# New job lists for the engines of a transformer layer over 16 batches

## The diff under test

All five job lists are new; the jobs and their instructions are the same. S of heads 12 to 15 and PV of heads 10 to 15 stand in the iteration after that of the batch's other heads (before, only PV of head 15 did), and so does the end of the GELU: up 3, tanh 3, and gelu and high of quarters 1 to 3 now stand with the offset -2. M of heads 0 to 3 stands in the iteration of its own batch and no longer in the one before, and the M jobs have other jobs between them in other places. In the run function a task of the prologue is now recognized by kind and number whatever its offset.

```diff
 PE_ORDER = [
-    ("S", 0, 0), ("M", 4, 0), ("S", 1, 0), ("PV", 15, -1), ("downA", 0, -2), ("down", 0, -2), ("~dnT", 0, 0),
-    ("~dnT", 1, 0), ("M", 5, 0), ("S", 2, 0), ("~dnT", 2, 0), ("xT", 0, 1), ("OT", 0, -1), ("PV", 0, 0),
-    ("M", 6, 0), ("D", 0, 1), ("S", 3, 0), ("OT", 1, -1), ("~dnT", 3, 0), ("M", 7, 0), ("D", 1, 1),
-    ("PV", 1, 0), ("PV", 2, 0), ("OT", 3, -1), ("B", 1, 0), ("S", 4, 0), ("~upB", 0, 0), ("~upB", 1, 0),
-    ("OT", 2, -1), ("~wo", 0, 0), ("KT", 0, 1), ("cT", 0, 1), ("~wo", 1, 0), ("M", 8, 0), ("PV", 3, 0),
-    ("S", 5, 0), ("projA", 0, -1), ("S", 6, 0), ("M", 9, 0), ("~n", 0, 0), ("PV", 4, 0), ("~wo", 2, 0),
-    ("~wo", 3, 0), ("Qr", 0, 1), ("M", 10, 0), ("PV", 5, 0), ("S", 7, 0), ("Qc", 0, 1), ("PV", 6, 0),
-    ("M", 11, 0), ("proj", 0, -1), ("B", 2, 0), ("~n", 1, 0), ("~wo", 4, 0), ("Qr", 1, 1), ("M", 12, 0),
-    ("PV", 7, 0), ("~wo", 5, 0), ("S", 8, 0), ("Qc", 1, 1), ("S", 9, 0), ("M", 13, 0), ("~n", 2, 0),
-    ("x2T", 0, -1), ("Qr", 2, 1), ("~wo", 6, 0), ("~wo", 7, 0), ("S", 10, 0), ("M", 14, 0), ("PV", 8, 0),
-    ("S", 11, 0), ("PV", 9, 0), ("M", 15, 0), ("up", 0, -1), ("PV", 10, 0), ("Qc", 2, 1), ("up", 1, -1),
-    ("PV", 11, 0), ("Qr", 3, 1), ("B", 3, 0), ("up", 2, -1), ("~dnB", 0, 0), ("S", 12, 0), ("M", 0, 1),
-    ("S", 13, 0), ("up", 3, -1), ("M", 1, 1), ("~n", 3, 0), ("M", 2, 1), ("Qc", 3, 1), ("M", 3, 1),
-    ("S", 14, 0), ("PV", 12, 0), ("S", 15, 0), ("PV", 13, 0), ("~mT", 3, 0), ("B", 0, 1), ("PV", 14, 0),
-    ("~mB", 3, 0), ("~dnB", 1, 0),
+    ("Qr", 3, 0), ("M", 0, 0), ("S", 12, -1), ("up", 3, -2), ("~dnT", 0, 0), ("M", 1, 0), ("~dnT", 1, 0),
+    ("PV", 10, -1), ("PV", 11, -1), ("M", 2, 0), ("S", 13, -1), ("M", 3, 0), ("S", 14, -1), ("~dnT", 2, 0),
+    ("PV", 12, -1), ("Qc", 3, 0), ("B", 0, 0), ("PV", 13, -1), ("~dnT", 3, 0), ("S", 15, -1), ("M", 4, 0),
+    ("S", 0, 0), ("PV", 14, -1), ("M", 5, 0), ("downA", 0, -2), ("M", 6, 0), ("down", 0, -2), ("xT", 0, 1),
+    ("PV", 15, -1), ("S", 1, 0), ("OT", 0, -1), ("M", 7, 0), ("~upB", 0, 0), ("~upB", 1, 0), ("D", 0, 1),
+    ("S", 2, 0), ("PV", 0, 0), ("~wo", 0, 0), ("OT", 1, -1), ("B", 1, 0), ("D", 1, 1), ("S", 3, 0),
+    ("OT", 3, -1), ("~wo", 1, 0), ("PV", 1, 0), ("S", 4, 0), ("PV", 2, 0), ("M", 8, 0), ("~n", 0, 0),
+    ("OT", 2, -1), ("S", 5, 0), ("M", 9, 0), ("~wo", 2, 0), ("KT", 0, 1), ("cT", 0, 1), ("~wo", 3, 0),
+    ("PV", 3, 0), ("projA", 0, -1), ("~n", 1, 0), ("~wo", 4, 0), ("M", 10, 0), ("~wo", 5, 0), ("S", 6, 0),
+    ("~n", 2, 0), ("Qr", 0, 1), ("~wo", 6, 0), ("M", 11, 0), ("proj", 0, -1), ("Qc", 0, 1), ("~wo", 7, 0),
+    ("PV", 4, 0), ("S", 7, 0), ("PV", 5, 0), ("B", 2, 0), ("Qr", 1, 1), ("S", 8, 0), ("M", 12, 0),
+    ("x2T", 0, -1), ("PV", 6, 0), ("Qc", 1, 1), ("S", 9, 0), ("PV", 7, 0), ("up", 0, -1), ("Qr", 2, 1),
+    ("S", 10, 0), ("up", 1, -1), ("M", 13, 0), ("~dnB", 0, 0), ("S", 11, 0), ("PV", 8, 0), ("M", 14, 0),
+    ("~n", 3, 0), ("up", 2, -1), ("M", 15, 0), ("~mT", 3, 0), ("~mB", 3, 0), ("PV", 9, 0), ("Qc", 2, 1),
+    ("B", 3, 0), ("~dnB", 1, 0),
 ]
 ACT_ORDER = [
...
-    ("exp", 9, 0), ("~wo", 6, 0), ("hi", 9, 0), ("x2T", 0, -1), ("Qr", 2, 1), ("exp", 10, 0), ("rhi", 1, 1),
-    ("hi", 10, 0), ("exp", 11, 0), ("hi", 11, 0), ("up", 0, -1), ("~wo", 7, 0), ("Qc", 2, 1), ("rhi", 2, 1),
-    ("up", 1, -1), ("tanh", 0, -1), ("shift", 3, 0), ("up", 2, -1), ("~dnB", 0, 0), ("exp", 12, 0),
-    ("high", 0, -1), ("tanh", 1, -1), ("up", 3, -1), ("tanh", 2, -1), ("high", 1, -1), ("hi", 12, 0),
-    ("exp", 13, 0), ("tanh", 3, -1), ("~n", 3, 0), ("hi", 13, 0), ("Qr", 3, 1), ("high", 2, -1),
-    ("high", 3, -1), ("Qc", 3, 1), ("exp", 14, 0), ("hi", 14, 0), ("exp", 15, 0), ("~dnB", 1, 0), ("hi", 15, 0),
-    ("shift", 0, 1), ("rhi", 3, 1),
+    ("~dnT", 0, 0), ("Qc", 2, 0), ("exp", 13, -1), ("high", 1, -2), ("tanh", 3, -2), ("~dnT", 1, 0),
+    ("hi", 13, -1), ("exp", 14, -1), ("high", 2, -2), ("hi", 14, -1), ("shift", 0, 0), ("~dnT", 2, 0),
+    ("high", 3, -2), ("Qr", 3, 0), ("~dnT", 3, 0), ("exp", 15, -1), ("Qc", 3, 0), ("rhi", 2, 0), ("hi", 15, -1),
+    ("~upB", 0, 0), ("xT", 0, 1), ("exp", 0, 0), ("hi", 0, 0), ("exp", 1, 0), ("OT", 0, -1), ("hi", 1, 0),
...
+    ("rhi", 0, 1), ("exp", 8, 0), ("x2T", 0, -1), ("Qr", 1, 1), ("hi", 8, 0), ("Qc", 1, 1), ("exp", 9, 0),
+    ("hi", 9, 0), ("~wo", 7, 0), ("up", 0, -1), ("Qr", 2, 1), ("exp", 10, 0), ("tanh", 0, -1), ("up", 1, -1),
+    ("~dnB", 0, 0), ("hi", 10, 0), ("exp", 11, 0), ("~n", 3, 0), ("up", 2, -1), ("~dnB", 1, 0), ("hi", 11, 0),
+    ("shift", 3, 0), ("rhi", 1, 1), ("tanh", 1, -1), ("tanh", 2, -1), ("exp", 12, 0), ("high", 0, -1),
+    ("up", 3, -1), ("hi", 12, 0),
 ]
 DVE_ORDER = [
-    ("ln1", 0, 1), ("max", 4, 0), ("lo", 0, 0), ("Qc", 3, 0), ("ln1x", 0, 1), ("norm", 3, -1), ("down", 0, -2),
-    ("max", 5, 0), ("lo", 1, 0), ("max", 6, 0), ("OT", 0, -1), ("lo", 2, 0), ("max", 7, 0), ("OT", 1, -1),
-    ("bias", 1, 0), ("scale", 0, 1), ("~blocks", 1, 0), ("OT", 3, -1), ("scale", 1, 1), ("lo", 3, 0),
...
-    ("~values", 2, 0), ("max", 13, 0), ("lo", 9, 0), ("x2T", 0, -1), ("max", 14, 0), ("Qc", 1, 1),
-    ("lo", 10, 0), ("max", 15, 0), ("lo", 11, 0), ("bias", 3, 0), ("~values", 3, 0), ("poly", 0, -1),
-    ("norm", 2, 0), ("gelu", 0, -1), ("Qc", 2, 1), ("poly", 1, -1), ("poly", 2, -1), ("max", 0, 1),
-    ("gelu", 1, -1), ("max", 1, 1), ("poly", 3, -1), ("gelu", 2, -1), ("max", 2, 1), ("gelu", 3, -1),
-    ("lo", 12, 0), ("lo", 13, 0), ("max", 3, 1), ("bias", 0, 1), ("lo", 14, 0), ("~nscale", 0, 0),
-    ("lo", 15, 0),
+    ("gelu", 1, -2), ("gelu", 2, -2), ("max", 1, 0), ("norm", 2, -1), ("poly", 3, -2), ("max", 2, 0),
+    ("lo", 12, -1), ("Qc", 2, 0), ("max", 3, 0), ("bias", 0, 0), ("lo", 13, -1), ("gelu", 3, -2),
+    ("lo", 14, -1), ("ln1", 0, 1), ("max", 4, 0), ("Qc", 3, 0), ("max", 5, 0), ("ln1x", 0, 1),
+    ("~blocks", 1, 0), ("lo", 15, -1), ("max", 6, 0), ("down", 0, -2), ("~scaled", 2, 0), ("norm", 3, -1),
+    ("lo", 0, 0), ("max", 7, 0), ("OT", 0, -1), ("~scaled", 3, 0), ("bias", 1, 0), ("lo", 1, 0), ("OT", 1, -1),
+    ("~signs", 2, 0), ("lo", 2, 0), ("scale", 0, 1), ("OT", 3, -1), ("lo", 3, 0), ("max", 8, 0),
...
+    ("lo", 7, 0), ("x2T", 0, -1), ("max", 12, 0), ("~values", 3, 0), ("Qc", 1, 1), ("lo", 8, 0), ("norm", 1, 0),
+    ("poly", 0, -1), ("lo", 9, 0), ("max", 13, 0), ("gelu", 0, -1), ("max", 14, 0), ("lo", 10, 0),
+    ("max", 15, 0), ("bias", 3, 0), ("poly", 1, -1), ("poly", 2, -1), ("~nscale", 0, 0), ("max", 0, 1),
+    ("lo", 11, 0),
 ]
...
 def run(order, task, prep_task):
 
+    mine = {(kind, k) for kind, k, d in order}
     for kind, k in PROLOGUE:
-        if (kind, k, 0) in order or (kind, k, 1) in order:
+        if (kind, k) in mine:
             task(Batch(0), (kind, k))
         elif kind not in TASKS:
             prep_task((kind, k))
```

More of the change, by code:

```diff
@@ L57 @@
 PE_ORDER = [
[14 rows of a table removed]
-    ("~mB", 3, 0), ("~dnB", 1, 0),
[15 rows of a table added]
 ]
 ACT_ORDER = [
-    ("~dnT", 0, 0), ("exp", 0, 0), ("hi", 0, 0), ("~dnT", 1, 0), ("exp", 1, 0), ("hi", 1, 0), ("exp", 2, 0),
[3 rows of a table removed]
-    ("exp", 5, 0), ("hi", 5, 0), ("exp", 6, 0), ("~n", 0, 0), ("~wo", 2, 0), ("~wo", 3, 0), ("hi", 6, 0),
-    ("Qr", 0, 1), ("exp", 7, 0), ("Qc", 0, 1), ("hi", 7, 0), ("~n", 1, 0), ("rhi", 0, 1), ("shift", 2, 0),
-    ("~wo", 4, 0), ("exp", 8, 0), ("~wo", 5, 0), ("Qr", 1, 1), ("Qc", 1, 1), ("~n", 2, 0), ("hi", 8, 0),
-    ("exp", 9, 0), ("~wo", 6, 0), ("hi", 9, 0), ("x2T", 0, -1), ("Qr", 2, 1), ("exp", 10, 0), ("rhi", 1, 1),
@@ L88 @@
-    ("shift", 0, 1), ("rhi", 3, 1),
+    ("~dnT", 0, 0), ("Qc", 2, 0), ("exp", 13, -1), ("high", 1, -2), ("tanh", 3, -2), ("~dnT", 1, 0),
+    ("hi", 13, -1), ("exp", 14, -1), ("high", 2, -2), ("hi", 14, -1), ("shift", 0, 0), ("~dnT", 2, 0),
+    ("high", 3, -2), ("Qr", 3, 0), ("~dnT", 3, 0), ("exp", 15, -1), ("Qc", 3, 0), ("rhi", 2, 0), ("hi", 15, -1),
+    ("~upB", 0, 0), ("xT", 0, 1), ("exp", 0, 0), ("hi", 0, 0), ("exp", 1, 0), ("OT", 0, -1), ("hi", 1, 0),
+    ("~upB", 1, 0), ("~wo", 0, 0), ("D", 0, 1), ("exp", 2, 0), ("OT", 1, -1), ("hi", 2, 0), ("shift", 1, 0),
@@ L89 @@
+    ("D", 1, 1), ("exp", 3, 0), ("OT", 3, -1), ("hi", 3, 0), ("~wo", 1, 0), ("exp", 4, 0), ("OT", 2, -1),
+    ("~n", 0, 0), ("~wo", 2, 0), ("exp", 5, 0), ("KT", 0, 1), ("~wo", 3, 0), ("cT", 0, 1), ("~n", 1, 0),
+    ("hi", 4, 0), ("~wo", 4, 0), ("rhi", 3, 0), ("~wo", 5, 0), ("~n", 2, 0), ("hi", 5, 0), ("~wo", 6, 0),
[4 rows of a table added]
+    ("shift", 3, 0), ("rhi", 1, 1), ("tanh", 1, -1), ("tanh", 2, -1), ("exp", 12, 0), ("high", 0, -1),
+    ("up", 3, -1), ("hi", 12, 0),
 ]
 DVE_ORDER = [
-    ("ln1", 0, 1), ("max", 4, 0), ("lo", 0, 0), ("Qc", 3, 0), ("ln1x", 0, 1), ("norm", 3, -1), ("down", 0, -2),
@@ L92 @@
-    ("max", 5, 0), ("lo", 1, 0), ("max", 6, 0), ("OT", 0, -1), ("lo", 2, 0), ("max", 7, 0), ("OT", 1, -1),
-    ("bias", 1, 0), ("scale", 0, 1), ("~blocks", 1, 0), ("OT", 3, -1), ("scale", 1, 1), ("lo", 3, 0),
```

(27 more changed lines are left out.)

## What the kernel has to compute

```python
def layer(x):                                  # x: (16, 256, 256) float32
    n = layernorm(x)
    c_q, c_kv = rms(n @ w_q_down.T), rms(n @ w_kv_down.T)       # 192 and 64 channels
    q = concat(c_q @ w_q_nope.T, rope(c_q @ w_q_rope.T))        # 16 heads, 128 + 64
    k = concat(c_kv @ w_k_nope.T, rope(n @ w_k_rope.T))
    a = softmax(q @ k.T * 192 ** -0.5) @ (c_kv @ w_v_up.T)
    x = x + a @ w_o.T
    h = gelu(layernorm(x) @ mxfp4(up_kernel) + up_bias)
    return x + h @ mxfp4(down_kernel) + down_bias
```

## Baseline

| what | value |
|---|---|
| time before, median of 3 (lowest to highest) | 1091.76 us (1091.29 to 1093.63) |
| the profiled execution: its own time, its span | 1091.15 us, 1089.1 us |
| TensorE (PE) matmul busy, share of the span | 905.7 us, 83% |
| VectorE (DVE) busy | 817.6 us, 75% |
| ScalarE (ACT) busy | 723.9 us, 66% |
| GpSimd (POOL) busy | 522.7 us, 48% |
| DMA queue 1, share of 16 engines | 18.6% |

### Profiler output for the unedited kernel

How to read it: one execution, slowest core, us unless ns; L and a number is a source line. 1 busy time by engine, 2 the same in 40 slices (tenths; PEclk the granted TensorE clock), 3 DMA queues, 4 the chain that set the end, 5 groups by cost and what they waited for, 6 DMA issues and landing times.

```text
span 1089.1 us, 25290 instructions
## 1 busy us (share of the span) xinstructions
PE 905.7 (83%) x9671; PEld 757.5 (70%) x9671; DVE 817.6 (75%) x1609; ACT 723.9 (66%) x1443; POOL 522.7 (48%) x680
## 2 busy tenths in 40 slices
PE   5347778989898989898989899898989898988654
PEld 4325566778696868686878778786968686867542
DVE  4885888787878787878787887878787878786522
ACT  3234465776768686859686867767686869594714
POOL 3045252646564555646364646465545546361101
PEclk9567898999999999999999999999999999999875
DMA  8112121121212111212121211212121112121000
GB/s 245 40 29 59 51 55 33 46 63 35 75 30 72 37 48 49 54 50 57 40 67 42 62 48 42 67 35 74 31 64 45 48 50 53 41 57 34 7 10 10
DMA packets 67158, 56.01 MB, mean 51 GB/s; under 512 B 15896, under 2 KB 65760, under 8 KB 67040
## 3 DMA queue, kind: packets, MB, share of 16 engines
q1 hardware_dynamic: 65856, 52.94, 18.6%
q10 hardware_dynamic: 1184, 1.48, 0.4%
HBM read 16.62 MB, written 4.19 MB: 19 GB/s over the span
## 4 chain that ended last, share of the span: by engine, by line
PE 50%; ACT 25%; issue 8%; POOL 8%; DVE 6%; DMA 2%; SPq 1%; POOLq 0%; ACTq 0%; DVEq 0%
PE bank_b L1148 14%; PE bank_l L1148 12%; PE bank_f L1148 8%; ACT quant L788 5%; PE bank_o L1148 5%; ACT bank_l L715 4%; ACT pt_hi L720 4%; PE bank_m L1337 3%; ACT quant L797 3%; PE bank_b L1285 3%; ACT late L803 3%; POOL rp L633 2%; POOL rp L638 2%; ACT rows L729 1%; ACT stage_c L767 1%
## 5 line engine op out<-in xcount | busy, mean ns | idle before, releaser
L715 ACT ACTIVATE bank_l<-bank_l,small 128x512 f32<-128x512 f32 x256 | 168.9, 660 | 169.8 <-PE bank_l L1148 169.6
L1026 DVE TENSOR_REDUCE nmax<-bank_m 128x2 f32<-128x512 f32 x256 | 175.4, 685 | 69.0 <-PE bank_m L1337 65.4
L830 DVE SCALAR_TENSOR_TENSOR pt_lo<-bank_l,pt_hi 128x512 f16<-128x512 f32 x256 | 173.9, 685 | 56.0 <-ACT pt_hi L720 54.7
L633 POOL TENSOR_TENSOR rp<-qraw,trig 128x512 f32<-128x512 f32 x64 | 82.2, 1285 | 221.5 <-ACT qraw L763 217.8
L720 ACT ACTIVATE pt_hi<-bank_l 128x512 f16<-128x512 f32 x256 | 151.7, 592 | 4.4 <-ACT bank_l L715 0.3
L1148 PE MATMUL bank_l<-rows,pick 128*128 128x256 bf16 x512 | 141.5, 276 | 0.0
L648 POOL TENSOR_TENSOR late<-quant,late 128x512 f16<-128x512 f32 x64 | 73.6, 1161 | 112.7 <-ACT late L803 112.7
L1148 PE MATMUL bank_l<-late,k_hi 128*128 128x256 f16 x512 | 99.9, 277 | 32.1 <-DVE pt_lo L830 18.9
L1148 PE MATMUL bank_o<-c_hi,pt_hi 128*128 128x65 f16 x1024 | 120.4, 195 | 7.3 <-DVE pt_lo L830 7.3
L1148 PE MATMUL bank_o<-c_lo,pt_hi 128*128 128x65 f16 x1024 | 120.6, 194 | 0.0
L1148 PE MATMUL bank_o<-c_hi,pt_lo 128*128 128x65 f16 x1024 | 119.4, 194 | 0.0
(11 more groups left out here) (240 smaller groups left out, 2704.6 us busy)
## 6 DMA issues: line engine op xcount, KB each, us to landing
q<-stage_r SPq DMA_DIRECT2D x256, 32.0 KB, 1.9
q<-stage_c SPq DMA_DIRECT2D x64, 128.0 KB, 2.4
late<-stage_c SPq DMA_DIRECT2D x64, 128.0 KB, 2.4
late<-stage_r SPq DMA_DIRECT2D x256, 32.0 KB, 1.9
xb<-L_attn_x_in SPq DMA_DIRECT2D x16, 256.0 KB, 2.9
out<-ob SPq DMA_DIRECT2D x16, 256.0 KB, 2.8
xf<-L_attn_x_in SPq DMA_DIRECT2D x15, 256.0 KB, 3.1
wo_n<-L_attn_w_o_in SPq DMA_DIRECT2D x4, 512.0 KB, 4.6
```

Of the source, the lines that this page charges most:

```text
L633: pool.tensor_tensor(r[:], u[:], trig[:, 0:1, :].to_broadcast([P, 2, S]), ALU.mult).then_inc(qr_parts, 1)
L715: act.activation(l_bank[h % 2][:], l_bank[h % 2][:], ACT.Exp, scale=inv_s).then_inc(probs_ready, 1)
L830: return dve.scalar_tensor_tensor(out=dst, in0=src, scalar=factor, in1=high, op0=ALU.mult, op1=ALU.subtract)
L1026: dve.tensor_reduce(nmax[:, h // QUAD % 2, :, h % QUAD], m_bank[:].rearrange("p (t s) -> p t s", t=QT), AX.X, ALU.max, negate=True).then_i ...
```

## Expected

TensorE was taken to bound the steady state: 1.8 us less waiting an iteration, less some 0.4 us of new waits, makes 1.4 us x 15 = 21 us, so 1071 us was predicted, with a range of 1045 to 1096 us.

## On the chip

The edit saved 6.2% of the run time.

The changed kernel takes 1024.61 us (median; 1022.83 to 1027.59) against 1092.7 us before, a ratio of 0.938 (95% interval 0.9353 to 0.9407): 68 us less, where 21 us were forecast and the range ended at 1045 us. The profiled execution, the slowest of the four (1027.59 us), has a span of 1025.5 us.

What follows compares the result with a forecast made beforehand.

Steps and rivals of the forecast that it cites:

- the at most 89 us: TensorE's steady state: three waits, 5.9 us an iteration x 15, as the most the reordering can win.
- the four changes of waits in an iteration: TensorE's steady iteration: 1.8 us less waiting, less some 0.4 us of new waits, 1.4 us x 15 = 21 us.
- 0.9 us for the maxima: TensorE's waits for the one bank_m, not yet freed by the maxima: from 2.4 to about 1.5 us an iteration.
- 0.9 us for the low parts: TensorE's waits for low parts of the probabilities, from the GELU stretch: from 2.1 to about 1.2 us an iteration.
- nothing for the rows: TensorE's waits for the shift rows: stay near 1.4 us an iteration.
- 0.4 us of new waits: M 2 and M 3 still behind two gelu jobs and one poly in VectorE's list: some 0.4 us an iteration.
- The head, put at nothing: The kernel's head keeps its work, as does the last batch's chain, so no gain is taken.
- The chain named as the way to slower: Logits 13 need low part 11, behind max 0, behind group 3's shift: 1 us more an iteration gives about 1107 us.
- a stretch spread over the seam of two iterations: GELU stretch: new lists spread it over two iterations, heads 12 to 15 mixed in; no separate size given.

## Looking back

### Why the prediction had the direction right and the size wrong

**Main cause.** The changed kernel is faster because TensorE, which bounds the steady state, waits less in each iteration: it stands still for 1.72 us where it was 5.58 us, 3.86 of the 4.16 us by which an iteration is shorter (53.76 after 57.92 us). Over 600 us the listed waits fell by 1.8 us an iteration for low parts, 1.34 us for shift rows and 0.67 us for the bank of the maxima. Undoing parts of the new order brings the waits back. With the high and low part of head 12 put behind the last tanh and gelu, logits 14 waited 2.42 us instead of 0.20 us and the kernel took 1079.75 us; with the products for the maxima close together again one of them waited 2.97 us and the kernel took 1082.84 us, against 1024.61 us as changed and 1092.7 us before. These 55 and 58 us are more than the waits: TensorE's granted clock fell in both runs, and of the 3.4 to 3.9 us that an iteration lost on the mean, 2.1 to 2.2 us are waiting and the rest slower matmuls.

**Where the work is bound.** That TensorE sets the pace held, and 68 us came of the at most 89 us that the forecast counted from 5.9 us an iteration. A whole iteration has 5.58 us, or 84 us; the 200 us that were read held four GELU stretches in 3.45 iterations.

**The step that failed.** The forecast priced the four changes of waits in an iteration at 0.9 us for the maxima, 0.9 us for the low parts, nothing for the rows and 0.4 us of new waits against them, together 1.4 us. Measured were 0.67, 1.8 and 1.34 us and no new wait, together 3.8 us. The largest misses are the rows, put at nothing without a reason (1.34 us, 20 us in 15 iterations), and the low parts, halved by feel (0.9 us too little, about 14 us). The head, put at nothing, gave 2.8 us. The mechanism, fewer waits of TensorE, was right.

**Low parts.** The forecast saw that the low part of head 12 stands behind the GELU's jobs (13.7 us without a low part) and took the wait to fall from 2.1 to 1.2 us. It fell from 2.0 to 0.2 us: between the low parts of heads 11 and 12 there are now 4.6 us. (Maxima 0 to 2 fill the old gap, not 0 to 3: max 3 starts at 570.13 us, behind it.) Both lists were at hand: in the new ones ScalarE's high parts and VectorE's low parts of heads 12 and 13 stand between GELU jobs.

**Rows.** The forecast kept the wait for the shift rows at 1.4 us. It went to zero. The diff shows why: B 1 stood directly ahead of logits 4, where half of that wait was (0.74 us), and now four jobs stand between; B 0 and B 3 also stand further ahead of the logits that need their rows. Putting the one place of B 1 back in the changed kernel cost 6.8 us (1031.44 us), with 0.5 us an iteration waited for rows.

**Maxima.** From 2.4 to about 1.5 us was forecast; over 300 to 900 us it went from 2.03 to 1.36 us. That term was about right as a difference of waits. What was not seen is how much the spacing protects: with M 2 directly behind M 1 and M 0 behind the logits of head 12, M 2 waited 2.97 us instead of 0.48 us.

**New waits.** The 0.4 us set against the gain for M 2 and M 3 didn't come on top: the wait of M 2 fell from 1.75 to 0.48 us and that of M 3 rose from 0.35 to 0.90 us, which together is the fall of the maxima's wait. The chain named as the way to slower (the low part of head 11 behind max 0, and that behind the group's shift) leaves logits 13 without a listed wait, and logits 14 wait 0.20 us.

**The slide.** The forecast speaks of a stretch spread over the seam of two iterations. That the last heads stand in the next iteration is worth nothing by itself: with only that done to the kernel before, it took 1090.79 us, ratio 0.9998. What counts is the order of the jobs.

**What stays open.** That the new order of the GELU stretch is enough by itself wasn't shown. A stretch rearranged by hand gave 1138.04 us, the changed order set into the old rest 1168.08 us, and the same with its joints mended 1087.23 us; each had new waits of 1.8 to 3.7 us in other places (for bias 0, for xn, for a bank that the GELU's first job on ScalarE had to free). So the measured gain belongs to the lists of all engines fitting together, and that a better mixture would keep part of it isn't excluded. How the 68 us divide is told only by the waits that went (1.8, 1.34 and 0.67 us an iteration). The runs that undo a part don't confirm the division: they don't restore the old order exactly, and the clock adds to two of them.

### What to carry to other kernels

With fixed job lists, write down for each job of the bounding engine which job of another engine releases it and what stands ahead of that one; a wait goes when the two orders agree, and one full engine (ScalarE at 3.97 of 4 us in that stretch, 69% on average) does no harm as long as what the bounding engine needs is spread among its other work. Price each wait from both lists, not by a common factor, and don't count on moving one job: the lump it leaves blocks the next consumer. Moving jobs across the seam of the repeating list was no change here. And look at the granted clock before reading a run's loss as the price of a wait.

### What the runs showed of the hardware

TensorE's granted clock added to the cost of some waits. From 300 to 900 us it is 1.00 in every window of 4 us in the kernel before, with waits of 1.75, 0.35 and 1.79 us close together, and in the changed kernel too, so the clock has no part in what an iteration of the changed kernel gained. But behind the 2.42 us of the high and low part put back it was 0.87 and 0.70 in the next two windows, behind the 2.97 us of the close maxima 0.68 and 0.89, and in the stretch rearranged by hand one window had 0.50 (1.2 of 2.4 GHz).

The run with the high and low part of head 12 put back shows the price, because in three of thirteen iterations, with the same waits, the clock stayed at 1.00: those take 55.98 to 55.99 us with 52.05 us of matmuls, the others 57.5 to 57.6 us with 53.6 to 53.7 us. So the fallen clock costs 1.5 to 1.6 us an iteration, beside 2.2 us for the wait itself.

In the kernel before with the shift rows made earlier (0.72, 1.61 and 0.86 us waited in the stretch), 11 us of waits in 600 us were won and as much was given back in slower matmuls, with 0.57 in one window; it took 1092.18 us, as before. What sets it off can't be read from these rows.

The Trainium skill, page "TensorE: Matmul & The Clock Gate", section "HAM oscillation — how this bites in real kernels", describes a kernel whose TensorE waits in every round and begins each next one at half rate; there the wait is for DMA. These traces agree in part: the clock is lower behind the long wait (0.68 and 0.87 in the first window), with VectorE as what is waited for, but with the parts of head 12 put back it stayed at 1.00 in three of thirteen iterations, so it doesn't fall in every round.
